# Reordering the issue of work around a ternary feed-forward layer

**Trace summary.** One profiled execution on the slowest core, in us unless ns is written; L12 is line 12 of the kernel. 1 busy time (PEld: TensorE's weight loads), 2 busy tenths in 40 slices (PEclk: granted clock), 3 DMA queues, 4 the chain that ended last, 5 costly groups with the idle time before them and its releaser, 6 DMA issues.

```text
span 410.5 us, 5068 instructions
## 1 busy us (share of the span) xinstructions
PE 319.8 (78%) x1878; PEld 143.2 (35%) x1878; DVE 294.3 (72%) x784; ACT 189.9 (46%) x201; POOL 56.4 (14%) x96
## 2 busy tenths in 40 slices
PE   8889889989798999986666899986900297999545
PEld 4532456645232222211245332333400182323233
DVE  5697774796979698796979660475788855607993
ACT  1316142465868999995473114311685222164000
POOL 5425901201050000010001020000000000200000
PEclk9989999989888999998686999998965589599959
DMA  5710000000000000000000000000000000000001
GB/s 166 257 55 2 1 2 0 2 0 1 2 0 0 2 0 2 0 0 2 0 2 0 2 0 2 2 0 0 0 0 1 0 2 0 2 0 2 0 2 51
DMA packets 3810, 5.72 MB, mean 14 GB/s; under 512 B 892, under 2 KB 3018, under 8 KB 3786
## 3 DMA queue, kind: packets, MB, share of 16 engines
q1 hardware_dynamic: 3786, 5.40, 3.9%
HBM read 4.86 MB, written 0.52 MB: 13 GB/s over the span
## 4 chain that ended last, share of the span: by engine, by line
PE 32%; DVE 25%; ACT 12%; issue 5%; POOL 1%; ACTq 0%; POOLq 0%; DVEq 0%
PE ps L818 4%; ACT eT L982 3%; ACT eT L1111 3%; PE ps L490 3%; PE ps L417 3%; PE ps L805 3%; DVE rden L1478 3%; PE ps L923 2%; DVE smax L1472 2%; PE ps L465 2%; ACT wide L1111 2%; PE ps L939 2%; DVE gmx L1878 2%; DVE y L1371 2%; DVE sig L1662 2%
## 5 line engine op out<-in xcount | busy, mean ns | idle before, releaser
L1240 POOL TENSOR_TENSOR rstd<-veps,minus_half 128x4 f32<-128x4 f32 x22 | 22.9, 1042 | 286.4 <-DVE veps L1354 286.4
L1478 DVE RECIPROCAL rden<-ps 128x256 f32<-128x256 f32 x12 | 21.0, 1753 | 32.3 <-PE ps L519 32.2
L982 ACT ACTIVATE eT<-ps 103x2048 f32<-103x2048 f32 (+2 forms) x16 | 30.0, 1877 | 27.5 <-PE ps L503 27.5
L417 PE MATMUL ps<-ones_bf 128*128 128x512 bf16 x127 | 35.3, 423 | 1.0 <-POOL ones_bf L1222 1.0
L1767 DVE TENSOR_SCALAR wide<-qT,textT 128x512 f32<-128x512 f32 x81 | 33.4, 481 | 1.4 <-ACT eT L1111 1.1
L1472 DVE TENSOR_REDUCE smax<-ps 128x16 f32<-128x1232 f32 (+1 forms) x24 | 28.4, 1225 | 6.5 <-PE ps L465 3.5
L965 ACT ACTIVATE yT<-ps 128x512 f32<-128x512 f32 x12 | 7.1, 599 | 46.6 <-PE ps L425 46.5
L805 PE MATMUL ps<-yT,blob 128*128 128x512 f32 x44 | 26.2, 679 | 0.0
L1371 DVE TENSOR_SCALAR y<-x_sb,mv,rstd 128x128 f32<-128x128 f32 x64 | 19.2, 366 | 8.7 <-POOL rstd L1240 8.5
L818 PE MATMUL ps<-wide,wpad 128*32 128x512 f32 x156 | 21.8, 626 | 3.6 <-ACT wide L1111 2.3
L818 PE MATMUL ps<-eT,wpad 128*32 128x512 f32 x152 | 21.1, 605 | 3.9 <-ACT eT L1111 3.9
(11 more groups left out here) (303 smaller groups left out, 635.5 us busy)
## 6 DMA issues: line engine op xcount, KB each, us to landing
blob<-blob_dram SPq DMA_DIRECT2D x2, 896.0 KB, 7.8
blob<-blob_dram SPq DMA_DIRECT2D x1, 647.0 KB, 5.6
blob<-blob_dram SPq DMA_DIRECT2D x1, 640.0 KB, 4.3
blob<-blob_dram SPq DMA_DIRECT2D x1, 580.0 KB, 5.1
x_sb<-x_dram SPq DMA_DIRECT2D x2, 256.0 KB, 3.1
out_dram<-x_sb SPq DMA_DIRECT2D x2, 256.0 KB, 2.3
blob<-blob_dram SPq DMA_DIRECT2D x1, 492.0 KB, 5.3
maskT_words<-mask_dram SPq DMA_DIRECT2D x1, 77.0 KB
```

The source lines that it names most:

```text
L417: nc.tensor.matmul(ps[:, bank, :], ones_bf[:], bc(ones_bf[:].unsqueeze(1), [P, 4, P]), start=True, stop=True)
L982: nc.scalar.activation(eT[0:c1 - c0, p, :, :], ps[0:c1 - c0, 0:4, :], ACT.Exp).then_inc(s.exp_ready, 1)
L1240: nc.gpsimd.tensor_tensor(rstd[:, h], veps[:, h], minus_half[:, h], ALU.pow).then_inc(s.rstd_ready, 1)
L1478: own.do(V.reciprocal(rden[:, n], sums_at(b)[:, n]))
```

**Old kernel.**

| | us |
|---|---|
| median of 3 runs | 413.0 (407.3 to 414.12) |
| the profiled execution's own time | 412.25 |
| its span in the trace | 410.5 |
| TensorE matmul busy | 319.8 (78%) |
| VectorE busy | 294.3 (72%) |
| ScalarE busy | 189.9 (46%) |
| GpSimd busy | 56.4 (14%) |

**Task.**

```python
def _L1_xattn_ref(features, masks, textual_features, q_masks, Ws, W, w, b, Wcw, bcw, Wcb, bcb):
    txt_proj = jnp.einsum('btd,de->bte', textual_features, Ws)
    feat_proj = jnp.einsum('bfd,de->bfe', features, W)
    h = jnp.tanh(txt_proj[:, None, :, :] + feat_proj[:, :, None, :] + b[None, None, :, :][..., 0, :])
    rho = jnp.einsum('bftd,d->bft', h, w[:, 0])
    rho = rho + (1.0 - qm)[:, None, :] * NEG
    att = jax.nn.softmax(rho, axis=-1)
    txt_h = jnp.einsum('bft,btd->bfd', att, textual_features)
    w_s = jnp.tanh(jnp.einsum('bfd,od->bfo', txt_h, Wcw) + bcw)
    b_s = jnp.tanh(jnp.einsum('bfd,od->bfo', txt_h, Wcb) + bcb)
    return w_s * features + b_s

def _L1_ffn_ref(x, w_gate, w_up, w_down):
    # bitlinear(x, w) = act_quant(x) @ weight_quant(w).T: 8-bit activations per token, ternary weights
    g = bitlinear(x, w_gate)
    u = bitlinear(x, w_up)
    h = jnp.square(jax.nn.relu(g)) * u
    return bitlinear(h, w_down)

x = x + _L1_xattn_ref(_layernorm(x), mask_BxS_ff1, ctx_1024, mask_BxS2_ik0, ...)
x = x + _L1_ffn_ref(_layernorm(x), L1_ffn_w_gate, L1_ffn_w_up, L1_ffn_w_down)
```

**Modification.** Batch 0's score chain is issued at smaller g on all three engines (`turn_rho(0)` at 22 for 24, `rho_shift(0)` at 26 for 28, `rho_exps(0)` at 26 for 29, `rho_ratios(0)` at 30 for 32, `rho_gates(0)` at 30 for 33, `rho_apply(0)` with the statistics at 33 for 36, and `scale_rows`, `token_scales` and `rho_level` at 36 for 39). Batch 0's tokens are transposed in bank 4 at g = 37, and the ternary layer's first tile is made around batch 1's score chain: `gate_up(0)` and `relu_squared(0)` ahead of its exponentials, `hidden(0)` on VectorE between `rho_shift(1)` and `rho_ratios(1)`. `gate_up(6)` and `gate_up(7)` come behind `down(0)` and `down(1)`, and the ScalarE steps of tiles 6 and 7 ahead of `hidden_turned(2)`.

```diff
--- before.py
+++ after.py
@@ -833,10 +833,11 @@
                         feature_rows(1)
                     if g == 10:
                         features(1)
-                    if g == 24:
+                    if g == 22:
                         turn_rho(0)
+                    if g == B * ROWS - 3:
+                        transposes(5, (4, 1), (0,))
                     g += 1
-            turn_rho(1)
 
 
             def gate_up(t):
@@ -867,22 +868,23 @@
                 ins.then_inc(s.down_psum, 1)
 
 
-            transposes(5, (0, 1), (0,))
-            for t in range(4):
+            gate_up(0)
+            turn_rho(1)
+            for t in range(1, 4):
                 gate_up(t)
             keep_busy("block 3", 7)
-            transposes(5, (0, 1), (1,))
+            transposes(5, (4, 1), (1,))
             gate_up(4)
             gate_up(5)
             turn_hidden(0)
             turn_hidden(1)
             down(0)
+            gate_up(6)
+            down(1)
+            gate_up(7)
             turn_hidden(2)
-            down(1)
-            gate_up(6)
             turn_hidden(3)
             down(2)
-            gate_up(7)
             down(3)
             for t in range(4, NT):
                 turn_hidden(t)
@@ -1113,11 +1115,10 @@
                     mixed_turned(1)
                 if g == 8:
                     copy_T(4, yT[0], (0, 4), halves=(1,))
-                if g == 29:
+                if g == 26:
                     rho_exps(0)
-                if g == 33:
+                if g == 30:
                     rho_gates(0)
-            rho_exps(1)
 
             def relu_squared(t):
                 act.wait_ge(s.gu_psum, t + 1)
@@ -1134,21 +1135,22 @@
                 nc.scalar.activation(hT_bf[t % 2][:], ps[:, 6 - 6 * (t % 2), :], ACT.Identity, bias=minus_magic[:],
                                      scale=1.0).then_inc(s.hT_ready, 1)
 
-            copy_T(5, qT_bf, (0, 1), bias=minus_magic[:], halves=(0,))
+            copy_T(5, qT_bf, (4, 1), bias=minus_magic[:], halves=(0,))
+            relu_squared(0)
+            rho_exps(1)
+            relu_squared(1)
             rho_gates(1)
-            relu_squared(0)
-            relu_squared(1)
             relu_squared(2)
             relu_squared(3)
-            copy_T(5, qT_bf, (0, 1), bias=minus_magic[:], halves=(1,))
+            copy_T(5, qT_bf, (4, 1), bias=minus_magic[:], halves=(1,))
             relu_squared(4)
             relu_squared(5)
             hidden_turned(0)
             hidden_turned(1)
+            relu_squared(6)
+            relu_squared(7)
             hidden_turned(2)
-            relu_squared(6)
             hidden_turned(3)
-            relu_squared(7)
             for t in range(4, NT):
                 hidden_turned(t)
 
@@ -1770,23 +1772,17 @@
 
                     if g == 22:
                         rho_columns(0)
-                    if g == 28:
+                    if g == 26:
                         rho_shift(0)
-                    if g == 32:
+                    if g == 30:
                         rho_ratios(0)
-                    if g == 36:
+                    if g == 33:
                         rho_apply(0)
                         statistics(0, x_tiles)
-                    if g == 39:
+                    if g == 36:
                         scale_rows(0, x_tiles, False)
                         token_scales(0)
                         rho_level(0)
-            rho_columns(1)
-            rho_shift(1)
-            rho_ratios(1)
-            rho_apply(1)
-
-
             def hidden(t):
 
                 h = wide[:, t * I1:(t + 1) * I1]
@@ -1794,6 +1790,13 @@
                 V.tensor_tensor(h, relu_g[t % 2], ps[:, 3 + 2 * (t % 2), :], ALU.mult).then_inc(s.h_ready, 1)
                 dve.wait_ge(s.h_ready, t + 1)
                 own.go(V.tensor_reduce(hmax[:, t:t + 1], h, AX.X, ALU.max, apply_absolute_value=True))
+
+            rho_columns(1)
+            rho_shift(1)
+            hidden(0)
+            rho_ratios(1)
+            rho_apply(1)
+
 
             def quantise_hidden(half):
 
@@ -1810,7 +1813,6 @@
                     V.tensor_scalar(h, h, hmax[:, t:t + 1], MAGIC, ALU.mult, ALU.add).then_inc(s.hq_ready, 1)
 
             statistics(1, x_tiles)
-            hidden(0)
             hidden(1)
             scale_rows(1, x_tiles, False)
             token_scales(1)
```

**After the run.** Slower: a run takes 0.66% more time than it did.

The changed kernel took 411.72 us in the median of 20 runs (408.04 to 416.85), the kernel before 411.6 us in 20 runs beside it (404.51 to 414.32). The ratio of undisturbed runs, which leaves out the disturbed ones on either side and so isn't the quotient of these medians, is 1.0066 (95% interval 1.0041 to 1.0092): the change made the kernel about 2.7 us slower. The means of all 20 runs, 412.7 and 410.6 us, differ the same way.

A forecast was written before the change was run, and what follows sets the result against it. ScalarE's tanh was taken to set the pace until group 39, then VectorE's serial path. A loss of 3.3 us less gains of 3.2 us came to about nothing: 412.5 us predicted, range 406 to 416.

The forecast's parts named there:

- gains of 3.2 us: On VectorE's serial path behind the last tanh: 1.3 us from one `hidden` in a wait, about 1.9 us from the last two tiles.
- The late tanh: ScalarE's last tanh, and with it batch 1's chain, comes about 3.3 us later: 3.6 us late, less 0.4 of slack.
- Its step on the way: VectorE's sums of group 38 end at 187.8 us instead of 184.22, with 3.9 us of batch 0's work ahead of them.
- an exponential whose table load moves up: Batch 0's exponentials, with a 1.28 us table load, move up by three tanh; `rho_ratios(0)` then comes at about 168.4 us.
- The first tile in the wait for the exponentials: VectorE idles 1.41 us for batch 1's exponentials; one `hidden`, about 1.3 us, fits in and takes 1.3 us off.
- the gain of the last tiles' move: VectorE's waits of 1.75 and 0.32 us for the last two tiles' squares: about 1.9 of 2.07 us back.
- the sum of nothing: Whole kernel: +3.3 us for the late last tanh less 3.2 us of gains on VectorE's path, about nothing.
- TensorE's slack: Transposing batch 0 at g = 37 only takes work out of TensorE's slack, so no cost was set for it.
- strongest way to the other side: TensorE granted a lower clock in the ternary layer and next attention too, some 9 us: 422 us; slower by over 2%: 0.03.

**Why the prediction was wrong.**

The main cause of the outcome: batch 0's `scale_rows`, `token_scales` and `rho_level`, about 3.95 us of VectorE, were moved ahead of the sums of groups 37 and 38. ScalarE waited 2.83 us for those sums, and its last tanh, on which batch 1's serial chain waits, came 3.41 us later. With these three calls alone put back behind the sums, the kernel went from a ratio of 1.0066 to 0.9937 (0.9900 to 0.9974) against the kernel before; with the earlier chain alone on the kernel before, it went to 1.0086 (1.0041 to 1.0132). The prediction forecast this loss, at 3.3 us, but set gains of 3.2 us against it, and these didn't cover it.

- **The late tanh held.** The prediction said that the three calls would push the last sums, with only part of it absorbed by earlier idle time, and put the last tanh about 3.3 us later. The traces have 3.41 us, and 3.40 us with the earlier chain alone. Its step on the way held too: counted from the first tanh of batch 1, group 20's, as in the trace before, the sums of group 38 should end at 187.8 us and ended at 187.7. Part of the reckoning was an exponential whose table load moves up; it took 1.28 us in both traces. The Trainium skill's page "ScalarE: Activation LUTs", section "What ACT_TABLE_LOAD costs", gives about 1283 ns, and the trace agrees.
- **The first tile in the wait for the exponentials held in the trace.** 1.3 us was expected. The norm's statistics behind the score chain start 7.09 us behind `rhoT` (VectorE's copy of the summed scores, with which the chain begins) with the change and 7.11 us before, so the chain itself isn't longer for it; the second tile's product starts 8.49 us behind `rhoT` with the change and, with the first tile still to be made in between, 9.82 us before: 1.33 us off. It wasn't timed alone.
- **The step that failed in the times is the gain of the last tiles' move, set at 1.9 us, and with it the sum of nothing.** With the projections of the last two tiles issued earlier, VectorE's waits of 1.75 and 0.32 us for them were to come off the time. In the changed kernel's trace both are gone, and the move alone made the stretch (from group 20's tanh to VectorE's maxima of the next attention's second score tile) 1.84 us shorter, but timed alone it gave 0.9994 (0.9958 to 1.0029), 0.2 us and at most 1.7. A possible part of the reason, which isn't shown: the waits were read from a trace with a granted clock of 0.62 there, and in the one trace where the same order ran at the full clock they were 0.49 and 0.32 us. With 3.5 us lost to the earlier chain as timed, 0.2 us won by the last tiles as timed, and 1.3 us by the first tile as traced, the sum is +2.0 us; measured were +2.7 (1.7 to 3.8). One timing points the other way: with the three calls put back and both gains kept, the kernel was 2.6 us faster than before (1.1 to 4.1), not far from the forecast 3.2.
- **The term that failed in the trace is TensorE's slack, put at nothing.** The prediction said that the transposes at g = 37 only take work out of slack. With the gap in TensorE's work filled, so that the clock stayed up, `rhoT` starts 2.60 us behind the last tanh's start, against 2.66 us before, so there it is so. With the three calls put back it was 3.04 us, also at a clock of 1.00. In the changed kernel's trace the clock fell to 0.51 behind a 2.21 us gap, and it was 3.95 us, 1.3 us more than before. The fall doesn't need the transposes: with the earlier chain alone it came too, and `rhoT` 3.57 us behind. So the changed kernel's stretch is 1.17 us longer in its trace: 3.41 for the tanh, 1.29 for this, and 3.53 back behind `rhoT`. The prediction's strongest way to the other side was a lower clock in the ternary layer and the next attention, 9 us in all, a figure with no rows behind it. It didn't come: from `rhoT` to the maxima the changed kernel took 40.63 us, and 40.61 us with the three calls put back. The Trainium skill's page "TensorE: Matmul & The Clock Gate", Part 1, says that "the default state is throttled, and activity releases the throttle"; this trace agrees, with a clock of 0.51 behind the gap and of 1.00 again from 190 to 192 us, behind four microseconds of matmuls. Another trace with a gap of 2.20 us kept a clock of 1.00, so the gap alone didn't decide. Filling the gap with eight matmuls kept the clock up, and the kernel still took 1.0100 (1.0052 to 1.0148), so this fall isn't shown to cost time.

What stays open: why the last tiles' move, whose stretch was 1.84 us shorter, gave only 0.2 us, and why the filled gap gave nothing. The code outside the stretch took between 324.9 and 330.0 us in eight traces, though no kernel changed it: 145.8 to 150.1 us of it ahead of the stretch and 177.7 to 180.1 us behind. So single traces can't say whether something was given back there. The recorded clocks help a little. The kernel before took about 2.4 us less for each 0.01 more of mean granted clock, over 35 runs. An estimate of the kernels at equal mean clock, from a line fitted to all runs whose clock is on record, is +2.4 us for the change (1.7 to 3.1), +3.4 (2.6 to 4.3) for the earlier chain alone, -0.6 (-1.5 to 0.2) for the last tiles' move alone and -0.6 (-1.5 to 0.3) with the three calls put back. By it the loss was sized about right and the gains together were nearer 1 us than 3.2; it is no more than an estimate, as the order can change the clock itself.

**What to carry to other kernels.**

An engine's idle time behind its last urgent instruction is the right place for work that nobody waits for yet; moved ahead of instructions that feed the pacing engine, such work became a wait of the pacing engine, here 2.83 us for 3.95 us of early work. Before reading a gain off a wait, look at the granted clock in that window: in the same order it was 1.75 us at a clock of 0.62 and, in a single trace, 0.49 us at 1.00. Then time the move alone, since a wait that goes in the trace need not come off the time. A sum of local terms that cancel should be trusted no further than the least certain of them.

**What the runs showed of the hardware.**

- The same idle gap ahead of the same matmuls (2.20 to 2.21 us) was followed by a granted clock of 0.51 in the changed kernel, of 0.65 and then 0.50 with the earlier chain alone, and of 1.00 in the changed kernel without the last tiles' move.
- Twelve f32 score matmuls took 1.92 us in all at a clock of 1.00 and 3.07 us where it was mostly at its lower level.
- One kernel, unchanged, took 404.42 us at a mean granted clock of 0.919 and 409.32 us at 0.885: more than the whole effect of this change.
